# Vision tower with window attention and experts, one core: the projection's bias moves to TensorE, ScalarE evicts first, and the later parts lag one step more

**Trace summary.** The page is one execution under the profiler, slowest core; times in us unless marked ns, Lnnn a source line. Parts: engine busy times, 40 slices in busy tenths (PEclk is TensorE's granted clock), DMA queues, the critical chain, the costliest instruction groups (busy, mean ns, idle before and its releaser), DMA issues.

```text
span 731.0 us, 40405 instructions
## 1 busy us (share of the span) xinstructions
PE 636.0 (87%) x16428; PEld 489.2 (67%) x16428; DVE 598.5 (82%) x1786; ACT 504.7 (69%) x1132; POOL 513.2 (70%) x694
## 2 busy tenths in 40 slices
PE   3698999999997767755999999999999999999995
PEld 2587887888787756644566666666666666666665
DVE  3564577777975569983999999999999999999994
ACT  3664587888975224541787888788887888878884
POOL 5453476767663236661688888888888888888887
PEclk9999955757665555555999999999999999999998
DMA  6022211211110000000000000000000000000000
GB/s 175 30 65 70 68 38 45 63 38 45 52 31 18 4 1 1 1 0 1 2 10 18 9 7 7 7 14 7 7 7 7 14 7 7 7 14 8 9 9 13
DMA packets 22377, 17.15 MB, mean 23 GB/s; under 512 B 14377, under 2 KB 20010, under 8 KB 22314
## 3 DMA queue, kind: packets, MB, share of 16 engines
q1 hardware_dynamic: 22314, 16.27, 8.5%
HBM read 9.84 MB, written 3.21 MB: 18 GB/s over the span
## 4 chain that ended last, share of the span: by engine, by line
PE 36%; POOL 20%; DVE 18%; issue 17%; ACT 7%; POOLq 1%; DMA 1%; DVEq 0%; SPq 0%; ACTq 0%
PE ps L922 10%; POOL yc L487 10%; PE ps L908 10%; POOL acc L493 8%; DVE ln_n L325 4%; DVE hl L854 4%; PE ps L892 4%; ACT hh L613 2%; DVE smax L301 2%; PE ps L873 2%; POOL xt L335 2%; ACT ye L621 2%; DVE h L734 1%; ACT xa L602 1%; PE ps L875 1%
## 5 line engine op out<-in xcount | busy, mean ns | idle before, releaser
L854 DVE SCALAR_TENSOR_TENSOR hl<-ps,hh 128x512 f16<-128x512 f32 (+1 forms) x400 | 258.8, 666 | 6.2 <-ACT hh L613 2.7
L613 ACT ACTIVATE hh<-ps 128x512 f16<-128x512 f32 (+1 forms) x400 | 233.0, 587 | 37.7 <-PE ps L1046 37.2
L1061 PEld LDWEIGHTS ps<-f_h,hh 128*128 128x128 f16 x1600 | 147.4, 98 | 75.3 <-DVE hl L854 37.9
L1061 PE MATMUL ps<-f_h,hh 128*128 128x64 f16 x1600 | 181.9, 193 | 17.7 <-DVE hl L854 17.6
L1063 PE MATMUL ps<-f_h,hl 128*128 128x64 f16 x1600 | 182.0, 193 | 0.0
L1062 PE MATMUL ps<-f_l,hh 128*128 128x64 f16 x1600 | 182.0, 193 | 0.0
L1062 PEld LDWEIGHTS ps<-f_l,hh 128*128 128x128 f16 x1600 | 143.9, 98 | 20.0
L1045 PE MATMUL ps<-xa,w_h 128*128 128x512 f16 (+1 forms) x400 | 151.2, 378 | 0.0
L487 POOL TENSOR_TENSOR yc<-ye,comb 128x256 f32<-128x256 f32 (+1 forms) x200 | 130.2, 651 | 29.2 <-ACT ye L621 11.4
L1046 PE MATMUL ps<-xb,w_l 128*128 128x512 f16 (+1 forms) x400 | 150.6, 377 | 0.0
L1063 PEld LDWEIGHTS ps<-f_h,hl 128*128 128x128 f16 x1600 | 144.2, 98 | 0.0
(11 more groups left out here) (147 smaller groups left out, 1401.4 us busy)
## 6 DMA issues: line engine op xcount, KB each, us to landing
xf<-in_x SPq DMA_DIRECT2D x24, 224.0 KB, 3.7
xv<-xs SPq DMA_DIRECT2D x28, 112.0 KB, 2.0
out_dram<-acc SPq DMA_DIRECT2D x24, 128.0 KB, 2.0
stage<-in_f SPq DMA_DIRECT2D x12, 128.0 KB, 3.3
xf<-in_x SPq DMA_DIRECT2D x8, 112.0 KB, 2.6
stage<-in_fb SPq DMA_DIRECT2D x4, 128.0 KB, 3.4
late_consts<-in_late SPq DMA_DIRECT2D x1, 357.0 KB
score_tables<-in_tables SPq DMA_DIRECT2D x1, 344.0 KB, 5.7
```

The lines of the kernel that those rows point to most:

```text
L613: nc.scalar.activation(hh[e % 2][:, m, 0:n], z_src(e, m, n), ACT.Relu).then_inc(S["h_hi"], 1)
L854: nc.vector.scalar_tensor_tensor(hl[e % 2][:, m, 0:n], z_src(e, m, n), 0.0, hh[e % 2][:, m, 0:n], ALU.max, ALU.subtract).then_inc(S["h_lo" ...
L1061: nc.tensor.matmul(dst, hi, f2_h[:, f * NM + m, :], start=False, stop=False, skip_group_check=True)
```

**Timings so far.**

| what | value |
|---|---|
| median of the runs | 729.22 us |
| the profiled execution, its own time / its span | 732.81 / 731.0 us |
| granted TensorE clock, mean / in the middle stage | 0.849 / 0.50 |
| middle stage, from the first eviction of the projection to the last Gram product | 263.2 to 330.0 us |
| one step of it (VectorE's eviction starts at 282.32, 284.82 and 287.33 us) | 2.50 us |
| busy in 285 to 295 us: PE, VectorE, ScalarE, GpSimd | 7.19, 9.46, 4.82, 6.50 us |

**Task.**

```python
h = _L0_tok_ref(x, w1, b1, w2, b2, pos_emb)        # shifted-window attention, ends in  out @ w2.T + b2
h = concatenate([broadcast_to(cls_tok, ...), h], axis=1)
h = h + _L0_attn_ref(_layernorm(h), ...)           # linear attention: needs the Gram matrix of all tokens
h = h + _L0_ffn_ref(_layernorm(h), ...)            # top-2 of 8 experts, 64 -> 256 -> 64
```

**Patch.** The bias b2 (with what the values' bias adds to it) is split into two fp16 rows of b2_h, row 0 the high part and row 32 the rest, and a product with one_rows, which holds ones in rows 0 and 32, puts it into PSUM ahead of the projection's products. ScalarE, instead of VectorE, evicts a block, and straight to res. It does so as the first operation of its step, without the copy that it made from h2 before. VectorE's statistics and normalisation read res. In VectorE's and GpSimd's lists every operation lags one step more, and so do `turned1` and `high1` on ScalarE. TensorE's order of blocks stays.

```diff
+        b2_h = sb("b2_h", [P, C], F16)
...
-            blocks_of(pool, [(lambda r, u, w, nt: ln_rstd(pool, r + 1, u, w, nt), 1),
-                             (lambda r, u, w, nt: ln_low(pool, r + 1, u, w, nt), 2)])
-            pool.wait_ge(S["kept"], G1 + 1)
+            blocks_of(pool, [(lambda r, u, w, nt: ln_rstd(pool, r + 1, u, w, nt), 2),
+                             (lambda r, u, w, nt: ln_low(pool, r + 1, u, w, nt), 3)])
...
             def keep(r, u, w, nt):
-                act.wait_ge(S["h_ready"], r + 1)
+                act.wait_ge(S["h_done"], r + 1)
                 if w == P:
-                    ins = nc.scalar.activation(res[:, bass.ds(r * NT, NT), :], h2[u][:, :, :], ACT.Copy)
+                    dst, n = res[:, bass.ds(r * NT, NT), :], P
                 else:
-                    ins = nc.scalar.activation(res_t[0:TAIL, :, :], h2[u][0:TAIL, :, :], ACT.Copy)
-                ins.then_inc(S["kept"], 1)
+                    dst, n = res_t[0:TAIL, :, :], TAIL
+                src = ps_h[u][0:n, 0:nt * C].rearrange("p (t c) -> p t c", c=C)
+                nc.scalar.activation(dst, src, ACT.Copy).then_inc(S["h_ready"], 1)
...
-            blocks_of(act, [(turned1, 3), (high1, 2), (keep, 0)])
+            blocks_of(act, [(keep, 0), (turned1, 4), (high1, 3)])
...
+            dve.wait_ge(S["vb_ready"], 1)
+            nc.vector.tensor_copy(b2_h[:, :], b2_bc[:, :]).then_inc(S["vb_ready"], 1)
+            dve.wait_ge(S["vb_ready"], 2)
+            nc.vector.tensor_tensor(b2_h[32:33, :], b2_bc[32:33, :], b2_h[32:33, :], ALU.subtract).then_inc(S["vb_ready"], 1)
...
-            def ln1(r, u, w, nt):
...
-                nc.vector.tensor_tensor(rows[0:n], src, b2_bc[0:n, None, :].broadcast_to([n, nt, C]),
-                                        ALU.add).then_inc(S["h_ready"], 1)
+            def kept_rows(r, w):
+                return res[:, bass.ds(r * NT, NT), :] if w == P else res_t[0:w, :, :]
...
-            blocks_of(dve, [(moments1, 1), (normal1, 2), (epsilon1, 1), (ln1, 0), (stats1, 0)])
+            blocks_of(dve, [(moments1, 2), (normal1, 3), (epsilon1, 2), (stats1, 1)])
...
             def project(r, u, w, nt):
...
+                nc.tensor.matmul(ps_h[u][0:n, 0:nt * C], one_rows[:, 0:n], b2_h[:, None, :].broadcast_to([P, nt, C]), start=True,
+                                 stop=False, skip_group_check=True)
                 for t in range(nt):
...
-                    nc.tensor.matmul(dst, o_h[:, cols], w2_h, start=True, stop=False)
+                    nc.tensor.matmul(dst, o_h[:, cols], w2_h, start=False, stop=False, skip_group_check=True)
```

More of the change, by code:

```diff
@@ L196, in swin_linattn_moe @@
                  "mA mB ends_done ends_copied gram_right mp_sum mp_hi y_done y_ready cadd xa_ready xb_ready gate_done gate_ready "
-                 "gdiff gmax gahead gshift gcount gsel gtotal grec comb_ready cls_in kept vb_done vb_ready gexp "
+                 "gdiff gmax gahead gshift gcount gsel gtotal grec comb_ready vb_done vb_ready gexp "
                  "z_done h_hi h_lo e_done ye_ready yc_ready acc_ready stored0 stored1 fw_load fw_hi fw_lo").split()
@@ L718, in _ @@
                         (turn, 4), (pairs, 5), (expert_low, 11)], None)
-            dve.wait_ge(S["vb_ready"], 1)
             dve.wait_ge(S["late"], 3 * 16)
-            def ln1(r, u, w, nt):
[L724 to L733, removed]
-                nc.vector.tensor_tensor(rows[0:n], src, b2_bc[0:n, None, :].broadcast_to([n, nt, C]),
-                                        ALU.add).then_inc(S["h_ready"], 1)
+            def kept_rows(r, w):
+                return res[:, bass.ds(r * NT, NT), :] if w == P else res_t[0:w, :, :]
             def stats1(r, u, w, nt):
                 dve.wait_ge(S["h_ready"], r + 1)
-                ln_stats(dve, h2[u][0:w, 0:nt, :], u, w, nt)
+                ln_stats(dve, kept_rows(r, w), u, w, nt)
             def moments1(r, u, w, nt):
@@ L749, in normal1 @@
                     dve.wait_ge(S["llo"], r - 1)
-                ln_normalise(dve, h2[u][0:w, 0:nt, :], r + 1, u, w, nt)
-            blocks_of(dve, [(moments1, 1), (normal1, 2), (epsilon1, 1), (ln1, 0), (stats1, 0)])
+                ln_normalise(dve, kept_rows(r, w), r + 1, u, w, nt)
+            blocks_of(dve, [(moments1, 2), (normal1, 3), (epsilon1, 2), (stats1, 1)])
             dve.wait_ge(S["g_done"], G1 + 1)
@@ L930, in _ @@
             pe.wait_ge(S["late"], 3 * 16)
+            pe.wait_ge(S["vb_ready"], 3)
             for b in range(B):
@@ L942, in project @@
                     dst = ps_h[u][0:n, t * C:(t + 1) * C]
-                    nc.tensor.matmul(dst, o_h[:, cols], w2_h, start=True, stop=False)
-                    nc.tensor.matmul(dst, o_h[:, cols], w2_l, start=False, stop=False)
-                    ins = nc.tensor.matmul(dst, o_l[:, cols], w2_h, start=False, stop=True)
+                    nc.tensor.matmul(dst, o_h[:, cols], w2_h, start=False, stop=False, skip_group_check=True)
+                    nc.tensor.matmul(dst, o_h[:, cols], w2_l, start=False, stop=False, skip_group_check=True)
+                    ins = nc.tensor.matmul(dst, o_l[:, cols], w2_h, start=False, stop=True, skip_group_check=True)
                 ins.then_inc(S["h_done"], 1)
```

**Predicted.** The prediction took a one-step ring through ScalarE's eviction and TensorE's projection to bound the middle stage: 21 x (4.05 - 2.50) = 32.5 us more, about 1 us given back, so 760.5 us, 8 times in 10 between 754 and 766.

**Effect.** Slower: a run takes 4.2% more time than it did.

The changed kernel takes 761.42 us (median of 4 runs, 760.76 to 763.84), beside 729.25 us of the kernel before on the same chip: the ratio is 1.0424, with a 95% interval from 1.0391 to 1.0456. It is slower by 32 us. The forecast was 760.5 us, between 754 and 766.

The account below looks back on a forecast made before the run.

Parts of the forecast that it names:

- The ring: Middle stage: high part of s-3 waits for projection of s, which waits for high part of s-4; 4.05 us in one step.
- The length of the ring: Middle stage: links from high part round to copy of the transposed block sum to 4.02 us, 4.05 with some slower projections.
- The bias product: TensorE's link in the ring, estimated at about 0.21 us for 256 columns.
- The number of steps, 21: Middle stage: the ring holds for 21 steps, as blocks 4 to 24 are evicted behind it; 32.5 us more.
- the give-back: Last three steps and the start of the middle stage: about 1 us given back.
- VectorE bounds it: Middle stage before the change, 25 steps of 2.50 us: VectorE is the bound, busy 9.46 us in 10.
- the way from GpSimd's root back to VectorE: Middle stage: binds once removing VectorE's 0.42 us eviction has shortened a step by some 0.3 us.
- steps of about 2.2 us would give 722 us: Middle stage rival: projection runs far enough ahead that ScalarE's eviction is not behind the ring; faster by over 0.2%: 0.03.

**Why the prediction held, and where one step of it failed.**

The main cause of the measured 32 us is a ring of waits that ScalarE's eviction at the head of its list and the one longer lag together close within one step. A step is one turn of the engines' lists, 25 in the middle stage; the high part is ScalarE's fp16 copy of a normalised block, the low part GpSimd's rest of it. Taken over the 21 intervals between the high parts of blocks 0 and 21, the step of the middle stage went from 2.53 to 4.08 us, 32.7 us in all; the last three steps give back 0.7, and the stage is 32.0 us longer, as is the median.

**The ring, and that it needs both the order and the lag.** The forecast said that on ScalarE the high part of block s-3 would now stand behind the eviction of s, this behind the projection of s, and this behind the Gram product of s-4, which needs the high part of s-4. That held. With ScalarE's eviction put back to the end of its step, all else as changed, the kernel took 732.03 us beside 731.56 of the kernel before (ratio 1.0000). With the longer lags undone and the eviction still first, 730.73 us beside 731.56. With TensorE projecting one block further ahead and all else as changed, 731.67 us beside 731.56. Each of the three gives the ring a second step to fit into, and with each the middle stage is back at 67.9 to 68.0 us from 100.2. In all three the work of the change is still done. So the eviction by ScalarE, the bias product and VectorE's reading of the residual's store cost no time by themselves, only as links of the ring.

**The length of the ring.** The forecast summed it from durations in the trace of before to 4.05 us, and the trace after has 4.08 on average. The bias product was taken as 0.21 us, an estimate, and stands in the trace with 0.22. With the bias left out of the changed kernel the stage was 3.1 us shorter, not 21 x 0.22 = 4.6, as some of the products behind it then came later. The number of steps, 21, held; the give-back was 0.7 us where about 1 was forecast.

**The step that failed: "VectorE bounds it. Taking its 0.42 us eviction away would shorten a step by some 0.3 us until the way from GpSimd's root back to VectorE binds", and with it "steps of about 2.2 us would give 722 us".** With the ring through the projection opened, VectorE did have its 0.42 us less of work (8.36 us busy in 10, beside 9.46 before), and the step stayed at 2.50 us on average in all three runs, which took 731 to 732 us. The way through GpSimd was mis-sized: it already had the 2.50 us. In the run with the eviction last it is, from one variance to the next: 0.24 us until GpSimd's root starts, the root 1.01, 0.18 until the normalising starts, and 1.07 for the normalising. Without what GpSimd's low part adds, the last term would be 0.90, as in the changed kernel, and the way 2.33 us (an estimate from these two traces). The low part stands right behind the root in GpSimd's list, and VectorE's first normalising instruction, started beside it, took 486 ns in place of 314. The kernel before has the same links: root 0.24 us behind the variance, low part 0.97 behind the root and 0.65 long, the next variance 0.64 behind its end, together 2.50. How the forecast came to 2.2 us is not on record.

A third ring has the same length at the clock of the kernel before, and the forecast did not name it: from the high part over the low part, the transposes and their copy on ScalarE back to the next high part, 2.51 us in the trace of before at a granted clock of 0.50. So the step of before was held three times, by the lengths in its trace: by VectorE's full list and by these two rings, and taking work off VectorE loosened only the first. A run with the eviction last and the variance ahead of the normalising opened the ring through the root; it took 726.98 us beside 731.60, with a stage of 64.8 us. Most of its steps were still 2.50 us at a granted clock of 0.50, and 2.29 at 0.85. How much it would gain with the whole stage at 0.50 is not shown. With ScalarE's copy moved behind the eviction too, the kernel took 723.71 us beside 731.60 (ratio 0.9885), with a step of 2.22 us at either level of the clock and VectorE busy 9.38 us in 10. The 2.2 us exist, but only after two more exchanges of order.

The Trainium skill, page "SBUF — State Buffer", section "Who interferes with whom", says that VectorE's tensor_scalar in a two-port mode and a GpSimd instruction take the same pair of ports, and that the one which comes second waits until the first has ended. The traces agree for the low part: the first normalising instruction took 486 ns when it started beside one and 314 with GpSimd idle, and the variance took 0.65 us in place of 0.16. They do not agree for the root: normalising instructions that ran beside GpSimd's root of 1.01 us kept their 301 ns. In which mode VectorE ran, and whether the ports are the reason, was not isolated by a run.

The granted clock differed between the traces: 0.50 (1.2 GHz) throughout the stage of the kernels before and after, and changing between 0.50 and full speed (2.4 GHz), 0.63 on average, in that of the run with the eviction last. It does not explain the 32 us. Before the change the stage had the short step at 0.50, the run with the eviction last has steps of 2.50 us in stretches at 0.50 too, and at that clock TensorE's whole part of the ring is 1.9 us of 4.0.

**What to carry to other kernels.**

When engines run fixed lists with lags, write down for each wait which block it is for, follow the waits once round, and divide the length of the ring by the number of steps it spans: an operation moved to the front of a list, harmless by itself, can take one step out of a ring that a longer lag has already shortened (here 4.0 us over three steps before the change, over two with either the new order or the longer lag, over one with both). Before counting on work taken off the fullest engine, look for rings of the same length beside it: here 0.42 us less work on VectorE in each of 25 steps brought nothing alone, and 7.9 us together with one exchange of order on VectorE and one on ScalarE. What these exchanges would bring without the change was not run. When the fullest engine falls from 9.5 to 4.7 us busy in 10 while the kernel gets slower, as here, look for a ring; the list of the longest waits names its links more plainly than the chain of waits.

**What the runs showed of the hardware.**

With the variance ahead of the normalising, a VectorE instruction as small as 128x4 elements took 0.65 us in place of 0.16 when it started 0.03 us behind GpSimd's low part, and it ended 0.03 us after it (286.75 and 286.72 us). In the same run VectorE's normalising of 128x64 elements kept 301 ns beside GpSimd's root, which took 1.01 us for 128x4 elements. ScalarE's eviction of 128x256 float32 from PSUM took 384 ns, where the copy from SBUF that it replaced took 407. Behind a bias product over 256 columns the next product started 0.22 us later at a granted clock of 0.50. Without the bias product the twelve products behind it lost about a third of that again in later starts, for which no run gives a reason.
